# Who adds the two halves of the feature map in a linear-attention and mixture-of-experts kernel: VectorE, or GpSimd in front of its outer products

## The chip, the cores and the metric

The kernel runs on one core of a Trainium2 chip. The metric is the device time of one execution in microseconds (us). Five engines work side by side, each with its own queue, and meet only at semaphores: TensorE (PE, with its weight loads as PEld), VectorE (DVE), ScalarE (ACT), GpSimd (POOL) and SyncE (SP), which issues most DMAs.

## The reference, cut to what matters

One layer on 2048 tokens of width 128: causal linear attention with 16 heads of 8, a layer norm, then a mixture of 8 experts of which each token takes 2, and a second layer norm. The part that the change touches is the feature map, `elu(x) + 1`, on the queries and the keys:

```python
q = jax.nn.elu(q) + 1.0
k = jax.nn.elu(k) + 1.0
kv = jnp.einsum('blhd,blhe->blhde', k, v)
kv_cumsum = jnp.cumsum(kv, axis=1)
k_cumsum = jnp.cumsum(k, axis=1)
out = jnp.einsum('blhd,blhde->blhe', q, kv_cumsum)
normalizer = jnp.clip(jnp.einsum('blhd,blhd->blh', q, k_cumsum), 1e-06, None)
out = out / normalizer[..., None]
```

`elu(x) + 1` is exp(x) for x up to 0 and x + 1 above. It can be written min(exp(x), 1) + relu(x), or exp(-relu(-x)) + relu(x).

## The kernel before, in words

The tokens go through the attention in 16 chunks of 128, in groups of four. The order of the work on each engine is written out by hand: `groups` (line 316) calls each engine's own `step(g, m, route)`, where m runs ahead of or behind the chunk that VectorE works on. The steps of a chunk n are:

- TensorE `project` (558) makes q, k and v into one PSUM bank. ScalarE `inputs` (777) takes them out: Exp of q and k into `eqk`, Relu of q and k into `rqk` (each 128x256, two buffers), a copy of v into `v1`.
- VectorE `features` (956) makes `qk` = min(eqk, 1) + rqk with one instruction, three chunks ahead of the chunk it attends to.
- GpSimd `outer` (453) multiplies v with k into `kv`, 128x1152. Its queue also has the low halves of the expert weights, `w_lo` (487), the powers `root` (466, 471) and the scatters (479), all in the order of `step` (490).
- TensorE `prefix` (561) transposes q into `qT_ps` and forms the running sum within the chunk, three products out of `kv`; `state` (574) and `inter` (581) carry what came before the chunk. ScalarE `copy_qT` (789) takes qT out.
- VectorE `attend` (975) forms `prod` (988) out of the PSUM banks, sums it to `num` (995), adds the part of earlier chunks, divides, and leaves `o`. Between these, at the calls of `between(i)`, it does the routing of the group before.

The routing of a group: `mean_and_variance` (1057, in the gaps of the next group's second chunk) ends with `vare` (1076); GpSimd makes `root` of it; VectorE's `shifts_of` (1079) makes `shift`; ScalarE normalises the rows, TensorE transposes them and forms the logits `lgs`; VectorE's `choose` (1085) picks two experts with some ten small operations (`r_m`, `r_eq`, `r_key`, `ind`, ...); `weigh_and_place` (1116) gives weights and rows (`pe`, `slot`); GpSimd scatters the rows to DRAM. In what follows group 0's routing lies beside chunks 5 to 8 and group 1's beside chunks 9 to 12.

A second stage then goes through 39 tiles of sorted rows, one expert each, and a third stage sums and normalises the result. The change does not touch these.

Of the kernel before, what the change touches and what calls it, by code (L numbers as in the profile page):

```python
# [15 lines left out]
D = 128  # L16
# [66 lines left out]
def build(nc, xT, x, wqkv, wo, rw, rscale, pes, gate_w, lin_w, consts, out):  # L83
# [4 lines left out]
    with ExitStack() as ctx:  # L88
# [354 lines left out]
        def _(pool):  # L443
# [8 lines left out]

            def outer(g, m):

                n, s = GROUP * g + m, m % GROUP
                pool.wait_ge(phi_done, n + 1)
                after(pool, pre_done, 3 * (n - GROUP + 1))
                a = v1[:, n % (2 * GROUP), :].rearrange("p (h e) -> p h e", e=HE).unsqueeze(3).to_broadcast([P, H, HE, HD])
                b = qk[:, s, D:2 * D].rearrange("p (h d) -> p h d", d=HD).unsqueeze(2).to_broadcast([P, H, HE, HD])
                pool.tensor_tensor(kv[:, s, :].rearrange("p (h e d) -> p h e d", e=HE, d=HD), a, b,  # L460
                                   ALU.mult).then_inc(kv_done, 1)
# [28 lines left out]
            def step(g, m, route):  # L490
# [6 lines left out]
                if exists(g, m + 2):  # L497
                    outer(g, m + 2)
# [54 lines left out]
        def _(pe):  # L553
            def project(g, m):
                n = GROUP * g + m
                pe.wait_ge(xT_loaded[m % GROUP], 16 * (g + m // GROUP + 1))
                after(pe, act_in, 3 * n)
                pe.matmul(qkv_ps[:, 0:3 * D], xTs[:, m % GROUP, :], w_qkv[:, :], start=True, stop=True)\  # L558
                  .then_inc(qkv_done, 1)
# [198 lines left out]
            pe.wait_ge(act_in, 3 * CHUNKS)  # L758
# [17 lines left out]
        def _(ac):  # L776
            def inputs(g, m):
# [3 lines left out]
                ac.activation(eqk[:, m % 2, :], qkv_ps[:, 0:2 * D], ACT.Exp).then_inc(act_in, 1)  # L781
# [5 lines left out]
                              ACT.Copy).then_inc(act_in, 1)  # L787

# [147 lines left out]
        def _(ve):  # L936
# [19 lines left out]
            def features(g, m):  # L956

                n, s = GROUP * g + m, m % GROUP
                ve.wait_ge(act_in, 3 * (n + 1))
                after(ve, state_done, n - GROUP + 1)  # L960
                after(ve, kv_done, n - GROUP + 1)
                ve.scalar_tensor_tensor(out=qk[:, s, :], in0=eqk[:, m % 2, :], scalar=1.0, in1=rqk[:, m % 2, :],  # L962
                                        op0=ALU.min, op1=ALU.add).then_inc(phi_done, 1)

# [10 lines left out]
            def attend(g, m, between):  # L975
# [4 lines left out]
                if exists(g, m + 3):  # L980
                    features(g, m + 3)
# [223 lines left out]
            def step(g, m, route):  # L1205
# [9 lines left out]
                else:  # L1215
                    if exists(g, m + 2):
                        features(g, m + 2)
# [172 lines left out]
```

## Time and profile before

| | us |
|---|---|
| median of 3 runs | 206.1 |
| lowest and highest | 204.37 and 206.42 |
| the profiled execution | 205.03 |
| its span | 203.2 |

The profile is of one execution. A row of the timeline has the start in the span, the duration, the engine, the line and the tiles: `out<-in`, and in brackets how long the engine sat idle before it and what ended that. A group by line has the count, the busy time in all, the mean of one in ns and the idle time before. A row of a stage has the busy time of PE, PEld, DVE, ACT and POOL with the number of instructions, then the granted clock of TensorE as a share of full speed (2.4 GHz), the DMA share and GB/s.

### The profile page before, as it was taken

The numbers are of one execution on the slowest core, as the hardware profiler recorded it, in microseconds if no ns is written. First come the engines' busy times: TensorE is split into PE (matmuls) and PEld (weight loads), VectorE is DVE, ScalarE is ACT, GpSimd is POOL, SyncE is SP. The second block draws the span as 40 slices with busy tenths as digits, with TensorE's granted clock in tenths as the row PEclk, the third lists the DMA queues.
The fourth block names the chain that finished last, engine by engine and source line by source line (L and its number), as shares of the span: only waits on it lengthen the run. The fifth ranks groups of instructions, "written<-read, shape, count | busy, mean of one in ns | idle before, by whom it ended". The sixth has DMA issues, their size and how long they took to land.

```text
span 203.2 us, 3404 instructions
## 1 busy us (share of the span) xinstructions
PE 158.2 (78%) x780; PEld 112.3 (55%) x780; DVE 147.4 (73%) x517; ACT 92.1 (45%) x310; POOL 133.6 (66%) x120
## 2 busy tenths in 40 slices
PE   3588999875889858997456988897999999860730
PEld 0245675543556536654444856785788888740520
DVE  0558999999999997799956679763566666513670
ACT  2333556465434562243547443464566666500380
POOL 7484459649954599836704887777777777751760
PEclk9999999999799996799955699999999999998597
DMA  5839700000000000100123113445543321117741
GB/s 148 234 92 313 315 15 18 13 13 13 0 0 15 16 26 15 39 28 15 52 56 91 40 52 94 131 146 146 135 118 109 105 77 55 52 52 209 231 129 52
DMA packets 18626, 17.56 MB, mean 86 GB/s; under 512 B 2880, under 2 KB 16192, under 8 KB 18480
## 3 DMA queue, kind: packets, MB, share of 16 engines
q1 hardware_dynamic: 16304, 12.66, 21.6%
q0 software_dynamic: 2304, 4.69, 7.2%
q8 instruction: 7, 0.11, 0.2%
q14 instruction: 11, 0.09, 0.1%
HBM read 10.62 MB, written 6.73 MB: 85 GB/s over the span
## 4 chain that ended last, share of the span: by engine, by line
PE 35%; DVE 25%; issue 12%; ACT 8%; SPq 7%; DMA 7%; POOL 3%; DVEq 0%; POOLq 0%; ACTq 0%
DVE prod L988 7%; PE bank L736 5%; PE bank L571 4%; DVE num L995 4%; PE bank L558 4%; PE bank L722 3%; ACT junk L815 3%; PE bank L724 3%; PE bank L723 3%; PE bank L744 2%; POOL both L522 2%; DMA pl<-both 2%; ACT rows L823 2%; DMA zin<-zbuf 2%; SPq L394 2%
## 5 line engine op out<-in xcount | busy, mean ns | idle before, releaser
L522 POOL DMA_INDIRECT both<-yout,zin x39 | 37.5, 962 | 11.8 <-issue 9.3
L460 POOL TENSOR_TENSOR kv<-v,qk 128x1152 f32<-128x1152 f32 x16 | 35.0, 2190 | 12.8 <-DVE qk L962 12.8
L479 POOL DMA_INDIRECT zbuf<-rows,slot x32 | 31.3, 979 | 13.0 <-issue 8.6
L571 PE MATMUL bank<-kv,C 128*128 128x432 f32 (+1 forms) x96 | 37.4, 530 | 0.0
L571 PEld LDWEIGHTS bank<-kv,C 128*128 128x128 f32 x96 | 18.8, 211 | 15.2 <-issue 14.1
L736 PE MATMUL bank<-w_l,actT 128*128 x156 | 25.0, 283 | 1.1 <-ACT actT L912 1.1
L736 PEld LDWEIGHTS bank<-w_l,actT 128*128 128x128 f32 x156 | 20.5, 190 | 9.2 <-issue 9.0
L988 DVE TENSOR_TENSOR prod<-bank,qk 128x432 f32<-128x432 f32 (+1 forms) x48 | 24.2, 548 | 1.1 <-PE bank L571 0.9
L1276 DVE COPY yout<-bank 128x128 f32<-128x128 f32 x39 | 11.3, 290 | 16.0 <-PE bank L736 14.9
L995 DVE TENSOR_REDUCE num<-prod 128x144 f32<-128x1152 f32 x16 | 21.6, 1353 | 0.5
L558 PE MATMUL bank<-w_qkv,xTs 128*128 128x384 f32 x32 | 16.9, 615 | 6.1 <-DMA xTs<-in_xT 3.5
L907 ACT ACTIVATE gelu<-bank 128x256 f32<-128x256 f32 x39 | 15.0, 385 | 14.5 <-PE bank L724 14.5
L722 PE MATMUL bank<-w_hi,zin_hi 128*128 x39 | 19.4, 498 | 2.8 <-DVE zin_lo L1261 2.7
L912 ACT COPY actT<-bank 128x256 f32<-128x256 f32 x39 | 14.6, 375 | 13.0 <-PE bank L744 12.6
L1269 DVE SCALAR_TENSOR_TENSOR act<-gelu,zin,bank 128x256 f32<-128x256 f32 x39 | 18.4, 473 | 0.8 <-ACT gelu L907 0.8
L724 PE MATMUL bank<-w_hi,zin_lo 128*128 x39 | 15.9, 408 | 0.0
L723 PE MATMUL bank<-w_lo,zin_hi 128*128 x39 | 15.9, 406 | 0.0
L744 PE MATMUL bank<-C,act 128*128 128x128 f32 x78 | 15.1, 276 | 0.0
L1261 DVE TENSOR_TENSOR zin_lo<-bank,zin_hi 128x128 fp32r<-128x128 f32 x39 | 11.3, 289 | 5.2 <-ACT zin_hi L902 2.3
L962 DVE SCALAR_TENSOR_TENSOR qk<-eqk,rqk 128x256 f32<-128x256 f32 x16 | 11.9, 747 | 3.3 <-ACT v L785 3.1
L781 ACT ACTIVATE eqk<-bank 128x256 f32<-128x256 f32 x16 | 6.2, 385 | 14.0 <-PE bank L558 14.0
L713 PE MATMUL bank<-C,zin 128*128 128x128 f32 x39 | 11.1, 289 | 1.4 <-DMA zin<-zbuf 1.1
(139 smaller groups left out, 320.3 us busy)
## 6 DMA issues: line engine op xcount, KB each, us to landing
zin<-zbuf SPq DMA_DIRECT2D x39, 65.0 KB, 2.1
w_g<-in_gate_w SPq DMA_DIRECT2D x4, 512.0 KB, 5.9
pl<-both SPq DMA_DIRECT2D x8, 256.0 KB, 4.8
xTs<-in_xT SPq DMA_DIRECT2D x16, 64.0 KB, 2.1
w_l<-in_lin_w SPq DMA_DIRECT2D x1, 1024.0 KB, 9.2
out<-pl SPq DMA_DIRECT2D x8, 128.0 KB, 1.8
both<-yout,zin POOLq DMA_INDIRECT x39, 2.3
zbuf<-pads SPq DMA_DIRECT2D x8, 65.0 KB
```

What stands on the lines that cost most here:

```text
L460: pool.tensor_tensor(kv[:, s, :].rearrange("p (h e d) -> p h e d", e=HE, d=HD), a, b, ALU.mult).then_inc(kv_done, 1)
L479: pool.indirect_dma_start(zbuf, bass.IndirectOffsetOnAxis(ap=slot[:, g, r, j:j + 1].bitcast(U32), axis=0), rows[:, GROUP * g + j, r, :], N ...
L522: pool.indirect_dma_start(both, bass.IndirectOffsetOnAxis(ap=zin[:, b, D + 1:D + 2].bitcast(U32), axis=0), yout[:, b, :], None).then_inc(p ...
L558: pe.matmul(qkv_ps[:, 0:3 * D], xTs[:, m % GROUP, :], w_qkv[:, :], start=True, stop=True)\
L571: pe.matmul(pre_ps[b][:, 0:c1 - c0], const("tri"), kv[:, s, c0:c1], start=True, stop=True)\
L722: pe.matmul(g, zin_hi[:, b % 2, :], hi, start=True, stop=False)
L723: pe.matmul(g, zin_hi[:, b % 2, :], lo, start=False, stop=False)
L724: pe.matmul(g, zin_lo[:, b % 2, :], hi, start=False, stop=True).then_inc(gate_done, 1)
L736: mm = pe.matmul(yout_ps(k), actT[:, b % 2, h, :], w_l[:, bass.ds(e * (HB * D) + h * D, D)], start=(h == 0), stop=(h == HB - 1))
L744: mm = pe.transpose(actT_ps[b % 2][:, h * P:(h + 1) * P], act[:, b % 2, h * P:(h + 1) * P], const("ident"))
L988: ve.tensor_tensor(prod[:, h0 * HE * HD:h1 * HE * HD].rearrange("p (h e d) -> p h e d", e=HE, d=HD), pre_ps[b][:, 0:cols].rearrange("p (h ...
L995: ve.tensor_reduce(num[:, :], prod[:, :].rearrange("p (c d) -> p c d", d=HD), AX.X, ALU.add).then_inc(summed, 1)
```

## The change

ScalarE makes relu(-x) into `eqk` where it made exp(x), and after relu(x) and the copy of v a fourth instruction turns `eqk` into exp(-eqk) in place. The minimum is gone, and the sum of the two halves is a plain addition on GpSimd, `features`, issued in front of the same chunk's `outer`. `act_in` counts four per chunk now; TensorE's `project` still goes ahead when the third is done.

```diff
@@ gpsimd
+            def features(g, m):
+
+                n, s = GROUP * g + m, m % GROUP
+                pool.wait_ge(act_in, 4 * (n + 1))
+                after(pool, state_done, n - GROUP + 1)
+                after(pool, kv_done, n - GROUP + 1)
+                after(pool, pre_used, 3 * (n - GROUP + 1))
+                pool.tensor_tensor(qk[:, s, :], eqk[:, m % 2, :], rqk[:, m % 2, :], ALU.add).then_inc(phi_done, 1)
+
...
                 if exists(g, m + 2):
+                    features(g, m + 2)
                     outer(g, m + 2)
@@ tensor
-                after(pe, act_in, 3 * n)
+                after(pe, act_in, 4 * n - 1)
@@ scalar
-                ac.activation(eqk[:, m % 2, :], qkv_ps[:, 0:2 * D], ACT.Exp).then_inc(act_in, 1)
+                ac.activation(eqk[:, m % 2, :], qkv_ps[:, 0:2 * D], ACT.Relu, scale=-1.0).then_inc(act_in, 1)
                 ac.activation(rqk[:, m % 2, :], qkv_ps[:, 0:2 * D], ACT.Relu).then_inc(act_in, 1)
...
+                ac.wait_ge(act_in, 4 * n + 1)
+                ac.activation(eqk[:, m % 2, :], eqk[:, m % 2, :], ACT.Exp, scale=-1.0).then_inc(act_in, 1)
@@ vector
-            def features(g, m):
-
-                n, s = GROUP * g + m, m % GROUP
-                ve.wait_ge(act_in, 3 * (n + 1))
-                after(ve, state_done, n - GROUP + 1)
-                after(ve, kv_done, n - GROUP + 1)
-                ve.scalar_tensor_tensor(out=qk[:, s, :], in0=eqk[:, m % 2, :], scalar=1.0, in1=rqk[:, m % 2, :],
-                                        op0=ALU.min, op1=ALU.add).then_inc(phi_done, 1)
...
-                if exists(g, m + 3):
-                    features(g, m + 3)
                 for b, (h0, h1) in enumerate(HEADS):
```

GpSimd's queue from the root of group 0 to the first scatters, before:

```order
L466 TENSOR_TENSOR root<-vare,C 128x8
L460 TENSOR_TENSOR kv<-v,qk 128x1152
L487 TENSOR_TENSOR w_lo<-w_g,w_hi 128x512 x2
L460 TENSOR_TENSOR kv<-v,qk 128x1152
L487 TENSOR_TENSOR w_lo<-w_g,w_hi 128x512 x2
L460 TENSOR_TENSOR kv<-v,qk 128x1152 x2
L479 DMA zbuf<-rows,slot 18304x130 x2
```

and the same place now:

```order
L475 TENSOR_TENSOR root<-vare,C 128x8
L460 TENSOR_TENSOR qk<-eqk,rqk 128x256
L469 TENSOR_TENSOR kv<-v,qk 128x1152
L496 TENSOR_TENSOR w_lo<-w_g,w_hi 128x512 x2
L460 TENSOR_TENSOR qk<-eqk,rqk 128x256
L469 TENSOR_TENSOR kv<-v,qk 128x1152
L496 TENSOR_TENSOR w_lo<-w_g,w_hi 128x512 x2
L460 TENSOR_TENSOR qk<-eqk,rqk 128x256
L469 TENSOR_TENSOR kv<-v,qk 128x1152
L460 TENSOR_TENSOR qk<-eqk,rqk 128x256
L469 TENSOR_TENSOR kv<-v,qk 128x1152
L488 DMA zbuf<-rows,slot 18304x130 x2
```

The four kv are those of chunks 8 to 11. Each has its feature addition right ahead of it, on the same queue; before, each waited for VectorE's.

ScalarE's queue around the first copy of qT, chunk 4's inputs ahead of it, before:

```order
L781 ACTIVATE eqk<-bank 128x256
L782 ACTIVATE rqk<-bank 128x256
L785 ACTIVATE v<-bank 128x16x8
L793 COPY qT<-bank 128x128
L781 ACTIVATE eqk<-bank 128x256
```

and now:

```order
L791 ACTIVATE eqk<-bank 128x256
L792 ACTIVATE rqk<-bank 128x256
L795 ACTIVATE v<-bank 128x16x8
L799 ACTIVATE eqk<-eqk 128x256
L805 COPY qT<-bank 128x128
L791 ACTIVATE eqk<-bank 128x256
```

One instruction has moved in between the copy of v and the copy of qT; it reads and writes `eqk` in SBUF.

## Rows read from the trace of the kernel before

**Rows 1.** Page, busy time, share of the span and instructions of each engine.

```profile
PE 158.2 (78%) x780; PEld 112.3 (55%) x780; DVE 147.4 (73%) x517; ACT 92.1 (45%) x310; POOL 133.6 (66%) x120
```

**Rows 2.** Busy time by stage, 60 to 70 us; columns as named in the row.

```profile
60.00:70.00 10.00, 9.02 (x44) 6.04 (x44) 9.66 (x35) 5.00 (x22) 4.84 (x4) 1.00 0.04 14
```

**Rows 3.** Groups by line and shape; columns: busy us, mean ns of one, idle before.

```profile
L460 POOL TENSOR_TENSOR kv<-v,qk 128x1152 f32<-128x1152 f32 x16 | 35.0, 2190 | 12.8 <-DVE qk L962 12.8
...
L962 DVE SCALAR_TENSOR_TENSOR qk<-eqk,rqk 128x256 f32<-128x256 f32 x16 | 11.9, 747 | 3.3 <-ACT v L785 3.1
...
L781 ACT ACTIVATE eqk<-bank 128x256 f32<-128x256 f32 x16 | 6.2, 385 | 14.0 <-PE bank L558 14.0
...
L823 ACT ACTIVATE rows<-y,shift,root 128x256 f32<-128x256 f32 x14 | 7.3, 594 | 6.8 <-DVE shift L1082 6.7
...
L544 POOL TENSOR_TENSOR pl<-pl 128x256 f32<-128x256 f32 x3 | 2.3, 758 | 6.2 <-DMA pl<-both 6.2
```

**Rows 4.** Timeline, two features of VectorE; columns: start, duration, engine, line.

```profile
33.42 0.94 DVE L962 SCALAR_TENSOR_TENSOR qk<-eqk,rqk 128x256 f32<-128x256 f32 x1
...
38.33 1.03 DVE L962 SCALAR_TENSOR_TENSOR qk<-eqk,rqk 128x256 f32<-128x256 f32 x1
```

**Rows 5.** Timeline of GpSimd, 31 to 60 us.

```profile
31.58 2.50 POOL L487 TENSOR_TENSOR w_lo<-w_g,w_hi 128x512 fp32r<-128x512 f32 x2
...
43.64 1.66 POOL L466 TENSOR_TENSOR root<-vare,C 128x8 f32<-128x8 f32 x1 [4.57 <-DVE vare L1076]
...
54.62 2.18 POOL L460 TENSOR_TENSOR kv<-v,qk 128x1152 f32<-128x1152 f32 x1
...
58.99 2.18 POOL L460 TENSOR_TENSOR kv<-v,qk 128x1152 f32<-128x1152 f32 x1 [2.18 <-DVE qk L962]
```

**Rows 6.** Timeline of TensorE, first attention chunk.

```profile
18.29 0.51 PE L585 MATMUL bank<-state_m,qT 128*128 128x144 f32 x2 [0.83 <-ACT qT L793]
```

**Rows 7.** Timeline of VectorE, group 0's routing, 43 to 59 us.

```profile
43.45 0.10 DVE L1076 TENSOR_SCALAR vare<-vrel 128x4 f32<-128x4 f32 x1
...
43.78 0.41 DVE L962 SCALAR_TENSOR_TENSOR qk<-eqk,rqk 128x256 f32<-128x256 f32 x1
...
44.11 1.48 DVE L988 TENSOR_TENSOR prod<-bank,qk 128x432 f32<-128x432 f32 x3
...
46.90 0.57 DVE L1082 TENSOR_TENSOR shift<-negm,root 128x4 f32<-128x4 f32 x1
...
52.88 0.17 DVE L1035 TENSOR_REDUCE r_m<-lgs 128x4 f32<-128x32 f32 x1
...
55.06 1.79 DVE L1026 TENSOR_TENSOR ind<-C,r_k 128x32 f32<-128x32 f32 x1
...
57.55 0.19 DVE L1026 TENSOR_TENSOR r_key<-r_eq,C 128x32 f32<-128x32 f32 x1
...
58.83 1.48 DVE L988 TENSOR_TENSOR prod<-bank,qk 128x432 f32<-128x432 f32 x3
```

**Rows 8.** Timeline of VectorE, group 1's routing, 68 to 87 us.

```profile
68.19 0.10 DVE L1076 TENSOR_SCALAR vare<-vrel 128x4 f32<-128x4 f32 x1
...
77.83 1.28 DVE L1026 TENSOR_TENSOR r_eq<-lgs,r_m 128x32 f32<-128x32 f32 x1
...
81.86 0.60 DVE L988 TENSOR_TENSOR prod<-bank,qk 128x432 f32<-128x432 f32 x1
...
86.58 0.22 DVE L1026 TENSOR_TENSOR pe<-pes_b,ind 128x64 f32<-128x64 f32 x1
```

**Rows 9.** Timeline of GpSimd beside it.

```profile
74.73 4.33 POOL L460 TENSOR_TENSOR kv<-v,qk 128x1152 f32<-128x1152 f32 x2
```

**Rows 10.** Timeline of TensorE, two prefix products.

```profile
61.79 2.10 PE L571 MATMUL bank<-kv,C 128*128 128x432 f32 x6
...
79.60 4.05 PE L571 MATMUL bank<-kv,C 128*128 128x432 f32 x6
```

**Rows 11.** Timeline of GpSimd, the last group's first root.

```profile
108.78 1.04 POOL L471 TENSOR_TENSOR root<-vare,C 128x4 f32<-128x4 f32 x1 [7.02 <-DVE vare L1064]
```

More of the change, by code:

```diff
@@ L757, in _ @@
             pe.wait_ge(wl_loaded, 16)
-            pe.wait_ge(act_in, 3 * CHUNKS)
+            pe.wait_ge(act_in, 4 * CHUNKS)
             pe.wait_ge(rank_used, last)
@@ L1215, in step @@
                 else:
-                    if exists(g, m + 2):
-                        features(g, m + 2)
                     if isinstance(g, int) and g == 0 and m == 0:
```

## The prediction, made before the result was known

> **What bounds the kernel now.** I read the page first: no engine is busy all the time, TensorE and VectorE lead with 78% and 73% [rows 1]. So the stage comes next. The busy times by stage show that from about 20 to 100 us, while the sixteen chunks go through the attention, VectorE has work for 9.66 of 10 us and GpSimd for 4.84 [rows 2]: VectorE sets the pace there. Then the groups by shape give the prices [rows 3], and the timelines of VectorE and GpSimd say which of those prices lie on the path [rows 4, 5, 7 to 9]. Last, the end: GpSimd waits 7.02 us for the last chunk's variance and then starts its row of scatters [rows 11]. So what the attention stage gains or loses arrives at the end in full, as long as GpSimd is not late by more than those 7 us. The sum is made against the profiled execution's own 205.0 us (span 203.2), which lies between the lowest and the highest of the three timed runs; their median is 206.1, so the forecast could as well stand 1 us higher.
>
> **What leaves VectorE.** Sixteen additions of 747 ns, 11.9 us [rows 3]. The first four run before VectorE has anything else that is urgent. Of the other twelve an undisturbed one takes 0.41 us and delays the products behind it by 0.33 us (43.78 to 44.11) [rows 7]. Two of those before group 0's variance are disturbed: 0.94 and 1.03 us [rows 4]. The row of GpSimd shows why: its two w_lo subtractions run from 31.58 to 34.08 [rows 5], and the feature that VectorE starts at 33.42 ends at 34.36, one undisturbed duration after them.
>
> So an operation of VectorE that reads two SBUF tiles stands still until GpSimd's running tensor operation is over. The same is seen at the shift of 46.90 (0.57 us for 4 columns) and the ind of 55.06, 1.79 us against kv's end at 56.80 [rows 5, 7]. The products do not stand still: they read a PSUM bank.
>
> The Trainium skill (SBUF — State Buffer, "Who interferes with whom") says that a VectorE instruction with two SBUF inputs contends with any GpSimd instruction that reads SBUF, and that the loser waits for the whole instruction. The w_lo and kv rows agree. The root, a power of 8 columns, does not: it runs from 43.64 to 45.30, and the feature at 43.78 takes its undisturbed 0.41 us inside it [rows 5, 7]. By the rule that feature would have lasted to about 45.7; the measurement decides, and I let the roots block nothing. Whether the new additions of 256 columns block like kv or not like the root, no row here shows. By the rule they do, and that gives the sum below; if they did not, one more small operation would get through ahead of kv 11, and the choice of group 0 would end some 0.4 us earlier (ind follows r_key), 209.2 in place of 209.6.
>
> **What ScalarE gets.** One more 128x256 pass per chunk. The trace has none of this shape and source, so the price lies between 385 ns (128x256 out of PSUM) and 594 ns (128x256 out of SBUF with scale and bias) [rows 3]; I take the lower, about 0.3 us of it before the next operation can start. ScalarE is half idle in the stage [rows 2], which hides it, but for one place: in chunk 0 TensorE waits 0.83 us for the copy of qT [rows 6], and the Exp now stands ahead of that copy. That costs 0.3 us once.
>
> **What GpSimd gets.** Sixteen additions of 128x256 at 758 ns, a shape that the trace has at its end [rows 3], so 12 us. That alone would be covered: chunk 10's kv is over at 56.80, while TensorE only starts on chunk 9's products at 61.79 [rows 5, 10].
>
> What is not covered is where they, and the kv behind them, now run. Before, kv 11 could not start until VectorE had issued feature 11, which it does when the routing of group 0 is chosen: GpSimd waits 2.18 us for it and starts at 58.99 [rows 5]. That wait kept GpSimd quiet during the end of choose, whose ten small operations all read two SBUF tiles. Now GpSimd makes its own features, the inputs are ready, and nothing holds it back. On its queue behind a group's root come features and kv without a gap.
>
> **Group 0**, counted from its variance V0 (43.55 before [rows 7]):
> - V0 comes earlier. Five features lie ahead of it; the first one's time goes to waiting for TensorE's cold products of chunk 1. The others give 0.33 x 4, and the two disturbed ones 0.53 and 0.62 on top: 2.5 us, less the 0.3 of ScalarE: **-2.2**.
> - GpSimd then runs the root (0.09 + 1.66), four times feature, handover and kv (0.76 + 0.09 + 2.19 = 3.04; the 0.09 is an estimate from variance to root) and two pairs of w_lo (2.50): 1.75 + 12.16 + 5.0 = 18.9 us in a row, to V0 + 18.9.
> - The shift stands behind kv 8, which is over at V0 + 4.8 (before, it ended at V0 + 3.9). From there to the maximum of the logits took 5.41 us before (47.47 to 52.88), a chain through ScalarE and TensorE that VectorE cannot shorten: V0 + 10.2 instead of 9.3.
> - Then choose begins while GpSimd has two w_lo, a feature, a kv, a feature and a kv to go. One small operation gets in at each border, as ind did. So the second r_key is free only at V0 + 18.9; from it to chunk 8's products took 1.28 us, 0.33 of it a feature. Those products start at V0 + 19.85; before it was 58.83, V0 + 15.28 [rows 7]. **+4.6**, with +0.5 as the case in which only the longer chain counts, and -1.8 if nothing blocks at all.
>
> **Up to group 1's variance** one more feature goes, **-0.3**. But TensorE now waits some 3 us longer for chunk 7's output. Its prefix products take 2.10 us at 61.79 and 4.05 us at 79.60, [rows 10]; the first is at the full clock (granted 1.00, 2.4 GHz [rows 2]), the second, behind a stretch of waiting, by its duration at the lower level of 1.2 GHz. One slow prefix is 0 to 2 us; I take **+0.5**.
>
> **Group 1**, from its variance V1 (68.29 before [rows 8]): root, feature 12 and kv 12 reach V1 + 4.8, two scatters take 2.5 (kv 13 started at V1 + 6.4, kv 12 without a feature was over at 3.9) [rows 9], features and kv 13 and 14 reach V1 + 13.4. The shift again waits until 4.8, r_eq comes at 10.5 and stands behind feature 14, r_key behind kv 14. From r_eq's end at 79.11 to chunk 12's products at 81.86 it took 2.75 us, 0.33 of it a feature: now V1 + 15.8 against 13.57, **+2.2** (bounds -0.5 and +2.2). Chunk 12's slow products, over at 83.65, were late by 0.7 us for VectorE, which comes later now: **-0.7**. Behind four more scatters (two such pairs, 5.0) feature 15 and kv 15 run from V1 + 18.4 to 21.4, and pe, which reads two SBUF tiles and came 4.7 us after chunk 12's products [rows 8], falls into that: 0 to +1.6. It hangs on all that goes before, so I take **+0.5**.
>
> **Sum:** -2.2 + 4.6 - 0.3 + 0.5 + 2.2 - 0.7 + 0.5 = +4.6, 209.6 us.
>
> **The rivals.**
> - *The additions leave and the blocking does not grow* (other side). Speaks for it: the engine that sets the pace loses 12 operations. Then V0 comes 2.2 earlier, the last four features give 4 x 0.33, the choosing costs what it cost: 205.0 - 3.5 = 201.5. It decides at kv 11: if that still starts behind the choice of group 0, this holds. Against it: nothing in the new queue waits for VectorE there.
> - *Only group 0 collides.* Group 1's order of blocked operations depends on tenths of a microsecond. Then -2.2 + 4.6 - 0.3 - 0.7 = +1.4, 206.4.
> - *Everything collides and TensorE falls to its low clock for long.* The two halves taken at 0.5 stand at 2.0 and 1.6: +7.2, 212.2.
>
> **How the numbers follow.** Forecast 0.53, the faster rival 0.12, only group 0 0.20, everything 0.15. About 1% (2 us) can be told from no change in this kernel. So faster 0.12, within 1% 0.20, slower 0.68. The range reaches from 204.0 to 212.5: it takes in the second rival with 2 us to spare and the third, and leaves out the first. Around the forecast alone it would be 207.5 to 211.5, from the bounds of the blocked terms.
>
> **What would show it.** Right: chunk 4 to 7's products earlier than now by up to 2 us or more; kv 8 to 11 without idle time on GpSimd; r_eq, r_key, ind and rest of group 0 each 0.5 to 2.2 us long, ending with a kv; chunk 8's products near 61 us in place of 58.83; the last root late by 4 to 5 us, and the end with it. Wrong: kv 11 still behind the choice, small operations of 0.2 us beside a running kv, a feature on GpSimd far from 0.76 us, or an end of the tile phase that moves by another amount than the last root.

## The result, and the profile after

The changed kernel takes 209.58 us (median of ten runs, 207.81 to 213.82) beside 206.7 us for the kernel before on the same chip: a ratio of 1.013, 95% interval 1.0079 to 1.0181. It is slower by a little more than 1%. Medians are of all runs, while the ratios and intervals here and below leave out the slower of the two states that executions fall into. The two profiled executions differ by more, 209.27 against 205.03 us, 4.2 us, because the one of before is quick: of the ten runs of that kernel only one took less. The forecast of +4.6 us, to 209.6, was made from that profiled execution; the medians moved by 2.9 us.

Busy time on the page, which answers to [rows 1]:

```profile
PE 158.8 (77%) x780; PEld 114.5 (55%) x780; DVE 143.4 (69%) x501; ACT 96.9 (47%) x326; POOL 145.2 (70%) x136
```

and the two groups of GpSimd and the one of ScalarE that matter, by shape, which answer to [rows 3]:

```profile
L469 POOL TENSOR_TENSOR kv<-v,qk 128x1152 f32<-128x1152 f32 x16 | 34.9, 2181 | 1.3
...
L460 POOL TENSOR_TENSOR qk<-eqk,rqk 128x256 f32<-128x256 f32 x16 | 11.6, 728 | 2.8 <-DVE prod L989 2.1 <-ACT eqk L799 0.7
...
L799 ACT ACTIVATE eqk<-eqk 128x256 f32<-128x256 f32 x16 | 6.9, 432 | 0.0
```

VectorE has 4.0 us of work less, GpSimd 11.6 more, all of it the sixteen additions at 728 ns. In front of the outer products GpSimd idles 1.3 us in all where it idled 12.8: the wait that had kept kv 11 back is gone. The Exp out of SBUF takes 432 ns. GpSimd in group 0's routing, to be laid beside [rows 5]:

```profile
41.38 1.67 POOL L475 TENSOR_TENSOR root<-vare,C 128x8 f32<-128x8 f32 x1 [4.04 <-DVE vare L1077]
43.02 0.72 POOL L460 TENSOR_TENSOR qk<-eqk,rqk 128x256 f32<-128x256 f32 x1
43.82 2.18 POOL L469 TENSOR_TENSOR kv<-v,qk 128x1152 f32<-128x1152 f32 x1
...
53.79 0.73 POOL L460 TENSOR_TENSOR qk<-eqk,rqk 128x256 f32<-128x256 f32 x1
54.60 2.23 POOL L469 TENSOR_TENSOR kv<-v,qk 128x1152 f32<-128x1152 f32 x1
56.80 0.72 POOL L460 TENSOR_TENSOR qk<-eqk,rqk 128x256 f32<-128x256 f32 x1
57.59 2.18 POOL L469 TENSOR_TENSOR kv<-v,qk 128x1152 f32<-128x1152 f32 x1
```

The root starts 0.09 us behind the variance (41.29), and from there to the end of kv 11 at 59.77 nothing is idle. VectorE beside it, which answers to [rows 7]:

```profile
44.30 1.72 DVE L1083 TENSOR_TENSOR shift<-negm,root 128x4 f32<-128x4 f32 x1
...
52.12 0.19 DVE L1036 TENSOR_REDUCE r_m<-lgs 128x4 f32<-128x32 f32 x1 [2.06 <-ACT lgs L850]
...
52.70 1.19 DVE L1027 TENSOR_TENSOR r_key<-r_eq,C 128x32 f32<-128x32 f32 x1
...
54.23 0.34 DVE L1027 TENSOR_TENSOR ind<-C,r_k 128x32 f32<-128x32 f32 x1
...
55.09 1.79 DVE L1027 TENSOR_TENSOR r_eq<-r_rest,r_m 128x32 f32<-128x32 f32 x1
56.92 0.65 DVE L1027 TENSOR_TENSOR r_key<-r_eq,C 128x32 f32<-128x32 f32 x1
...
57.89 1.93 DVE L1027 TENSOR_TENSOR ind<-C,r_k 128x32 f32<-128x32 f32 x1
...
60.03 1.48 DVE L989 TENSOR_TENSOR prod<-bank,qk 128x432 f32<-128x432 f32 x3
```

Read the two together, end against end. The shift, four columns, takes 1.72 us and ends at 46.02, as kv 8 does (43.82 + 2.18 = 46.00). The first r_key ends at 53.89 with the w_lo pair (51.35 + 2.49 = 53.84), the second r_eq at 56.88 with kv 10, the second r_key at 57.57 with the addition of chunk 11, the last ind at 59.82 with kv 11. Each border lets one operation in; what stands next is blocked by the operation behind. Where nothing runs on GpSimd the same operations take 0.15 to 0.19 us. In group 1, to be laid beside [rows 8, 9], r_eq stands behind the end of kv 14, and w behind kv 15:

```profile
79.97 2.18 POOL L469 TENSOR_TENSOR kv<-v,qk 128x1152 f32<-128x1152 f32 x1
...
87.94 2.17 POOL L469 TENSOR_TENSOR kv<-v,qk 128x1152 f32<-128x1152 f32 x1
```

```profile
80.13 2.06 DVE L1027 TENSOR_TENSOR r_eq<-lgs,r_m 128x32 f32<-128x32 f32 x1
...
84.59 1.48 DVE L989 TENSOR_TENSOR prod<-bank,qk 128x432 f32<-128x432 f32 x3
...
88.57 1.56 DVE L1027 TENSOR_TENSOR w<-w,r_elog 128x4 f32<-128x4 f32 x1
```

The stage from 60 to 70 us, which answers to [rows 2], and of TensorE the wait in the first attention chunk [rows 6], a prefix product [rows 10] and the logits of groups 0, 1 and 2:

```profile
60.00:70.00 10.00, 8.81 (x45) 5.92 (x45) 9.68 (x36) 6.13 (x27) 3.00 (x3) 1.00 0.04 14
```

```profile
18.53 0.51 PE L595 MATMUL bank<-state_m,qT 128*128 128x144 f32 x2 [1.13 <-ACT qT L805]
...
50.02 1.84 PE L622 MATMUL bank<-w_r,zT 128*128 128x8 f32 x8 [0.28 <-ACT zT L841]
...
63.30 2.10 PE L581 MATMUL bank<-kv,C 128*128 128x432 f32 x6
...
77.71 1.84 PE L622 MATMUL bank<-w_r,zT 128*128 128x8 f32 x8 [0.20 <-ACT zT L841]
...
102.35 1.84 PE L622 MATMUL bank<-w_r,zT 128*128 128x8 f32 x8
```

TensorE waits 0.3 us longer for qT at the start. The prefix product at 63.30 takes the 2.10 us of the full clock, and the granted clock of the stage is 1.00. The logits took 1.03 us each before the change, here those of group 2:

```profile
99.60 1.03 PE L612 MATMUL bank<-w_r,zT 128*128 128x8 f32 x8 [0.28 <-ACT zT L829]
```

At 1.84 they run at the lower level of 1.2 GHz; the granted clock from 50 to 60 us, where group 0's lie, is 0.66 (before 0.83). And the end, which answers to [rows 11]:

```profile
112.49 1.04 POOL L480 TENSOR_TENSOR root<-vare,C 128x4 f32<-128x4 f32 x1 [8.14 <-DVE vare L1065]
```

The last group's first root is 3.71 us later than before, the end of the span 4.3 us.

### The profile page after: what moved, and what is told of

Read it like the earlier page. It is cut to its first block, busy times and chain, and to the rows that moved or that the text cites. A ratio compares the mean times of both kernels' runs of the same rounds, so it can differ in the third digit from the quotient of the medians.

```text
span 207.5 us, 3432 instructions
## 1 busy us (share of the span) xinstructions
PE 158.8 (77%) x780; PEld 114.5 (55%) x780; DVE 143.4 (69%) x501; ACT 96.9 (47%) x326; POOL 145.2 (70%) x136
## 4 chain that ended last, share of the span: by engine, by line
PE 42%; DVE 22%; ACT 9%; issue 8%; SPq 7%; DMA 7%; POOL 2%; POOLq 0%; DVEq 0%; ACTq 0%
PE bank L581 7%; PE bank L746 6%; PE bank L568 5%; DVE prod L989 4%; PE bank L732 3%; PE bank L734 3%; PE bank L733 3%; ACT rows L835 3%; DMA pl<-both 3%; PE bank L622 3%; PE bank L754 3%; DVE r_eq L1027 2%; DMA zin<-zbuf 2%; DVE num L996 2%; ACT junk L827 2%
## 5 line engine op out<-in xcount | busy, mean ns | idle before, releaser
L581 PE MATMUL bank<-kv,C 128*128 128x432 f32 (+1 forms) x96 | 36.7, 521 | 0.0
L1275 DVE COPY yout<-bank 128x128 f32<-128x128 f32 x39 | 11.3, 291 | 15.6 <-PE bank L746 15.4
L924 ACT COPY actT<-bank 128x256 f32<-128x256 f32 x39 | 14.6, 374 | 12.8 <-PE bank L754 12.3
L733 PE MATMUL bank<-w_lo,zin_hi 128*128 x39 | 15.8, 406 | 0.0
L460 POOL TENSOR_TENSOR qk<-eqk,rqk 128x256 f32<-128x256 f32 x16 | 11.6, 728 | 2.8 <-DVE prod L989 2.1
```

The source lines that it names most:

```text
L581: pe.matmul(pre_ps[b][:, 0:c1 - c0], const("tri"), kv[:, s, c0:c1], start=True, stop=True)\
L733: pe.matmul(g, zin_hi[:, b % 2, :], lo, start=False, stop=False)
```

## The experiments

All times of a stretch are in us. V0 and V1 are the ends of the variances of group 0 and 1. "Choose 0" runs from V0 to chunk 8's products, "weigh 0" from there to V1, "choose 1" from V1 to chunk 12's products, "rest" from there to the last group's first root. They are read from one profiled execution of each kernel. Ratios are to the kernel before on the same chip as that run, whose median there was 206.5 to 207.4 us.

| kernel | V0 | choose 0 | weigh 0 | choose 1 | rest | last root | median, ratio and interval |
|---|---|---|---|---|---|---|---|
| before | 43.55 | 15.28 | 9.46 | 13.57 | 26.92 | 108.78 | 206.7 |
| changed | 41.29 | 18.74 | 8.95 | 15.61 | 27.90 | 112.49 | 209.58, 1.013 (1.0079 to 1.0181) |
| e1_quiet_choose | 41.38 | 15.75 | 10.89 | 14.04 | 28.13 | 110.19 | 208.36, 1.010 (1.0017 to 1.0183) |
| e2_quiet_shift | 41.98 | 19.38 | 11.29 | 15.66 | 26.85 | 115.16 | 213.03, 1.0325 (1.0262 to 1.0388) |
| e3_exp_only | 42.94 | 15.27 | 9.92 | 13.79 | 26.84 | 108.76 | 206.43, 0.9983 (0.9935 to 1.0032) |
| e5_all_gates | 41.60 | 14.92 | 14.11 | 15.56 | 35.34 | 121.53 | 217.76, 1.054 (1.0465 to 1.0614) |
| e7_wlo_early | 42.33 | 17.03 | 8.93 | 15.37 | 27.34 | 111.00 | 211.17, 1.0196 (1.0113 to 1.0278) |
| e8_clear | 41.75 | 17.03 | 8.92 | 14.05 | 29.35 | 111.10 | 211.05, 1.0143 (1.0064 to 1.0223) |
| e9_twice | 41.73 | 19.78 | 10.40 | 14.90 | 28.38 | 115.19 | 215.57, 1.0392 (1.031 to 1.0474) |
| e10_before_clear | 44.00 | 14.23 | 11.10 | 13.79 | 27.48 | 110.60 | 210.56, 1.0069 (0.9978 to 1.016) |
| f1_before_warm | 44.04 | 15.30 | 10.20 | 13.55 | 26.08 | 109.17 | 205.87, 0.9966 (0.9921 to 1.001) |
| f2_after_warm | 42.18 | 18.74 | 11.72 | 15.38 | 26.54 | 114.56 | 211.02, 1.0256 (1.0195 to 1.0317) |
| f3_clear_warm | 41.83 | 15.20 | 8.92 | 13.08 | 29.05 | 108.08 | 205.04, 0.9968 (0.993 to 1.0005) |
| f4_before_clear_warm | 44.57 | 12.43 | 9.88 | 12.46 | 28.25 | 107.59 | 205.26, 0.9964 (0.9922 to 1.0007) |

### Is it ScalarE's fourth pass?

The first theories were L (VectorE's operations with two SBUF inputs stand behind GpSimd's tensor operations), A (ScalarE's fourth pass is the price) and P (GpSimd's load makes its consumers late). e3_exp_only makes the ScalarE half of the change alone: the kernel before with Relu(-x), Relu(x), copy, Exp(-), and the addition still on VectorE.

```diff
-                ve.scalar_tensor_tensor(out=qk[:, s, :], in0=eqk[:, m % 2, :], scalar=1.0, in1=rqk[:, m % 2, :],
-                                        op0=ALU.min, op1=ALU.add).then_inc(phi_done, 1)
+                ve.tensor_tensor(qk[:, s, :], eqk[:, m % 2, :], rqk[:, m % 2, :], ALU.add).then_inc(phi_done, 1)
```

> ScalarE's half of the change alone: relu(-x), relu(x), v and Exp in place as in the changed kernel, but the addition of the two stays on VectorE where it was. Theory L: the kernel before plus 0.3 us for the first copy of qT, 206.5 to 207.5 us, ratio 1.000 to 1.004. Rival A: the fourth pass is the price, so most of the loss stays, 209 to 210 us. Rival P: as L.

206.43 us, a ratio of 0.9983 to the kernel before (0.9935 to 1.0032), and the last root at 108.76 in place of 108.78. A falls: the price is on GpSimd's side.

### Does GpSimd's queue end the choosing?

e1_quiet_choose takes GpSimd out of choose: the additions and kv of chunks 10 and 11 (and 14 and 15) wait for its end.

```diff
+                    if route in (2, 3):
+                        pool.wait_ge(dlog_done, g)
                     features(g, m + 2)
```

> The changed kernel with one wait more: GpSimd holds the features of chunks 10, 11 and 14, 15 back until VectorE has finished choosing for the group (dlog_done). Theory L (VectorE's small operations with two SBUF inputs stand still behind GpSimd's kv and features): from the maximum of the logits to chunk 8's products it takes 7.9 us in the changed kernel; r_eq and r_key still meet w_lo, the rest goes free, so about 4.5 us; group 1's r_eq falls from 2.06 to about 0.2 us. In all 4 to 5.5 us less than the changed kernel, 204 to 205.5 us, ratio to before 0.985 to 0.995. Rival A (ScalarE's fourth pass is the price) and rival P (GpSimd's load makes everything late): a wait more helps nothing, 209 to 211 us.

VectorE of e1_quiet_choose:

```profile
52.20 0.19 DVE L1038 TENSOR_REDUCE r_m<-lgs 128x4 f32<-128x32 f32 x1 [2.05 <-ACT lgs L852]
...
55.73 0.19 DVE L1029 TENSOR_TENSOR ind<-C,r_k 128x32 f32<-128x32 f32 x1
...
57.13 1.70 DVE L991 TENSOR_TENSOR prod<-bank,qk 128x432 f32<-128x432 f32 x3 [0.91 <-PE bank L583]
...
60.86 1.39 DVE L1033 TENSOR_SCALAR r_esum<-r_elog 128x4 f32<-128x4 f32 x1
```

From r_m to the products it takes 4.9 us in place of 7.9, the 3 us that L asks for, and the last ind takes 0.19 in place of 1.93. Of that and group 1's gain the last root gets 2.3 us, the span 1.8 and the median 1.2; the intervals of the two ratios overlap, so the runs by themselves don't tell the two kernels apart. Three things took the rest: chunk 8's products now wait 0.91 us for TensorE; kv 11, moved behind choose, blocks r_esum for 1.39 us; and at chunk 12's products VectorE waits 0.78, 0.83 and 0.29 us for TensorE. So the size in the expectation, 204 to 205.5, was wrong, and a theory C was needed: where the blocking goes, TensorE at its lower clock is late next.

e9_twice asks the other way round. The additions of chunks 10 and 11 are done twice, the first time into a tile that nobody reads, so GpSimd has 1.5 us more to do in choose and no consumer is late for it.

```diff
+                if n in (10, 11):
+                    pool.tensor_tensor(twin[:, n - 10, :], eqk[:, m % 2, :], rqk[:, m % 2, :], ALU.add)
```

> The changed kernel, with the additions of chunks 10 and 11 done twice on GpSimd (the first time into a tile that nothing reads), nothing left out: GpSimd's queue between group 0's w_lo and the end of kv 11 is 1.5 us longer, just where choose runs. Kv 11 would then end at about 61.2 us; TensorE starts on chunk 9's part after that, so no one who reads kv is late. Theory L: the last blocked operation of choose ends with kv 11, so chunk 8's products start 1.5 us later (61.5) and the end comes 1.5 us later: 211.1 us, span 209.0; less (0.5) if one more small operation slips through at the borders that the two more operations make. Rival P (time is lost because kv is late): 209.6, unchanged.

GpSimd and VectorE of e9_twice:

```profile
59.33 2.23 POOL L472 TENSOR_TENSOR kv<-v,qk 128x1152 f32<-128x1152 f32 x1
```

```profile
59.44 2.14 DVE L1118 TENSOR_TENSOR r_dlog<-r_gap,root 128x4 f32<-128x4 f32 x1
...
61.51 1.48 DVE L992 TENSOR_TENSOR prod<-bank,qk 128x432 f32<-128x432 f32 x3
```

Kv 11 ends at 61.56, and r_dlog, an operation of four columns, stands from 59.44 to 61.58 beside it. In the changed kernel kv 11 ended at 59.77 and the products came at 60.03; in e2_quiet_shift at 61.09 and 61.36. The products follow kv 11 by 0.3 us or less in all three, wherever it ends. Counted from V0, kv 11 ends 1.35 us later here, and choose 0 is 1.04 us longer, as three small operations more got through ahead of it, r_dlog being the last one blocked. P is rejected by that: even the prefix products of chunk 9 start only at 65.16, long after kv 11. But the time rose by 6.0 us for 1.5 us of GpSimd's, far above L's 211.1. The last root is 2.7 us later than in the changed kernel; choose 0 makes 1.04 of it and weigh 0 1.45, where VectorE waited 0.61 and 0.66 us for chunk 9's products. The other 3.3 us lie behind the last root, in stages that do the same work in both kernels: the granted clock was 0.86 from 120 to 140 us and 0.91 from 140 to 160, where it was 1.00 in the changed kernel. What lowered it there is not shown. The blocking is where L says; its price at the end is not only the blocked time.

### Is the shift worth freeing?

In e2_quiet_shift kv 8 and kv 12 wait until the shift is done. In e5_all_gates kv 8 waits for the shift, kv 9 for choose, kv 10 for weigh (12 to 14 alike), and the last w_lo pair stands behind kv 11.

```diff
                     features(g, m + 2)
+                    if route in (0, 1, 2):
+                        pool.wait_ge((shift_done, dlog_done, route_done)[route], g)
                     outer(g, m + 2)
```

> The changed kernel with one wait more: GpSimd holds kv 8 and kv 12 (not their features) back until VectorE has made the group's shift. Theory L: the shift falls from 1.7 to about 0.15 us and the logits come about 1.6 us earlier, but the choice of group 0 still ends only with GpSimd's row of features and kv, which ends 0.3 us later than now: 209 to 210 us, ratio 1.01 to 1.016. If the blocked shift and the longer chain to the logits were the price: 1.6 us less in each of two groups, 206 to 207 us. Rivals A and P: no change, 209 to 211 us.

> The changed kernel with GpSimd's kv placed where VectorE reads PSUM: kv 8 and 12 wait for the shift, kv 9 and 13 for the end of choosing, kv 10 and 14 for the group's slots (route_done); features wait for nothing more, and the last two w_lo come behind kv 11. Theory L: the shift and nearly all of the choice go free, VectorE keeps what it gained on chunks 4 to 8 (2.3 us) and loses about 5 us of blocking: 201 to 203 us, ratio 0.972 to 0.983. Rivals A and P: 209 us or more, since kv comes later for TensorE.

Both are far worse than any theory had it, 213.03 and 217.76 us. In e2_quiet_shift the shift takes 0.15 us, V0 to its end 3.16 in place of 4.73, and the logits take 1.03. Of these 2.4 us only 0.95 are left at r_m (V0 + 9.88 in place of 10.83): ScalarE's queue has the passes of chunk 11 ahead of the copy of the logits, they wait for eqk's buffer, and that for chunk 9's addition.

```profile
50.62 0.38 ACT L793 ACTIVATE eqk<-bank 128x256 f32<-128x256 f32 x1 [1.28 <-POOL qk L460]
...
51.63 0.20 ACT L852 COPY lgs<-bank 128x32 f32<-128x32 f32 x1
```

TensorE's logits were over by 50.5, but their copy comes at 51.63, behind the pass that waited 1.28 us for GpSimd. Choose 0 still ends with kv 11, 0.6 us later from V0 than in the changed kernel, as L had it. The larger loss, 2.3 us, is in weigh 0: the granted clock from 60 to 70 us is 0.66, where it was 1.00. In e5_all_gates it is that chain at its worst: an addition queues behind a gated kv, and ScalarE stands still for it 13.6 us in all, with the group's normalising and copies behind.

```profile
L793 ACT ACTIVATE eqk<-bank 128x256 f32<-128x256 f32 x16 | 6.2, 385 | 25.8 <-POOL qk L460 13.6 <-PE bank L570 12.2
```

What it teaches of the change: with the addition on GpSimd, its in-order queue is now also in front of ScalarE and TensorE. A wait put on a kv reaches both.

### Can the queue be cleared without waits?

e7_wlo_early moves the w_lo pairs: three of them one step up, the last behind kv 11. e8_clear also moves two scatters behind kv 14. e10_before_clear has the same two moves in the kernel before.

```diff
-                low = GROUP * g + m - 4
+                low = {(0, 3): 0, (0, 4): 1, (0, 5): 2, (1, 5): 3}.get((g, m), -1)
...
-                if route == 0 and g >= 2:
-                    scatter(g - 2, (1,))
                 if route == 2 and g >= 2:
-                    scatter(g - 2, (2, 3))
+                    scatter(g - 2, (1, 2, 3))
```

> The changed kernel, with the w_lo subtractions at other places of GpSimd's queue: the first three pairs one step earlier each (behind kv 5, 6 and 7, so before group 0's variance), the last pair behind kv 11. Nothing is left out. Behind group 0's variance V0 the queue is then root and four times feature and kv, 13.9 us in place of 18.5. Theory L (VectorE's operations with two SBUF inputs stand behind GpSimd's tensor operations): the shift is blocked by kv 8 as before, r_m at V0 + 10.8, the last blocked one of choose ends with kv 11 at V0 + 13.9, chunk 8's products at V0 + 15.2 (in the changed kernel V0 + 18.7), up to 0.7 lost in weigh beside the last w_lo pair; sum -3: 206.6 us, 205.8 to 207.4. Theory C (what remains after the first experiment is TensorE at its low clock: blocking that goes comes back as VectorE's waits for TensorE): choose is 3 us shorter all the same, but chunk 8's products then wait 1 to 2 us for prefix products of 3 to 4 us: 208 to 208.5. Rival P (GpSimd's load as such makes kv late): GpSimd does the same work, 209.6.

> The kernel of the run before, and the two scatters that stood behind kv 12 in group 1's routing (and in those after it) moved behind kv 14, in front of the other four. Nothing is left out. Theory L: as there in group 0; in group 1 features and kv 12 to 14 are over at V1 + 10.9, just as choose begins at V1 + 10.5, so that r_eq stands for 0.4 us at most, and chunk 12's products start at V1 + 13.6 in place of 15.6: another -2.0, 204.6 us, 203.6 to 205.6, below the kernel before. Theory C: the gain of group 1 comes back in waits for TensorE's prefix of 3 to 4 us: 207 to 208. Rival P: 209.6.

> The kernel before the change (min and add on VectorE), with the w_lo pairs and the scatters moved as in e8_clear. Nothing is left out. It says what the order of GpSimd's queue is worth without the change, and so whether the change pays once its collisions are gone. Theory L: in group 0 the ind that stood 1.6 us behind kv 10 is free; the features of 0.94 and 1.03 us move to where w_lo now runs (two or three features still blocked); group 1 loses its blocked operations too: -1.5 to -3, 204.5 us, 203.5 to 205.5. Theory C: 206 to 207. If L holds and the ready features are worth their 0.33 us each, e8_clear ends 1 to 2 us below this one; if they end within 0.5 us, VectorE's relief is lost to something else.

In e7_wlo_early choose 0 is 1.7 us shorter, not 3.5. The expectation had overlooked that kv 11 now ends at 55.9, before choose does, so that the w_lo pair behind it blocks in its turn:

```profile
55.87 2.48 POOL L496 TENSOR_TENSOR w_lo<-w_g,w_hi 128x512 fp32r<-128x512 f32 x2
```

```profile
55.99 1.19 DVE L1099 SCALAR_TENSOR_TENSOR r_rest<-ind,lgs 128x32 f32<-128x32 f32 x1
...
57.47 0.93 DVE L1027 TENSOR_TENSOR r_eq<-r_rest,r_m 128x32 f32<-128x32 f32 x1
```

In e8_clear group 1's choose is free from end to end, its ind takes 0.19 us, and choose 1 falls from 15.6 to 14.05. But then VectorE waits for TensorE, 0.78, 0.83 and 0.28 us at chunk 12's products. e10_before_clear shows it most plainly. VectorE and TensorE there:

```profile
54.26 0.19 DVE L1024 TENSOR_TENSOR ind<-C,r_k 128x32 f32<-128x32 f32 x1
...
58.23 0.61 DVE L986 TENSOR_TENSOR prod<-bank,qk 128x432 f32<-128x432 f32 x1 [1.72 <-PE bank L569]
59.67 1.12 DVE L986 TENSOR_TENSOR prod<-bank,qk 128x432 f32<-128x432 f32 x2 [0.83 <-PE bank L569]
```

```profile
56.54 3.75 PE L569 MATMUL bank<-kv,C 128*128 128x432 f32 x6
```

The ind that stood for 1.79 us takes 0.19 [rows 7], VectorE is ready at 56.5, and then waits 1.72 and 0.83 us for prefix products that take 3.75 us; at the full clock they take 2.10 [rows 10]. None of the three is faster than the kernel before (ratios 1.0196, 1.0143 and 1.0069, the last with an interval from 0.9978). C gained, and L's figures for the end (206.6, 204.6 and 204.5) fell.

### What is left of it at the full clock?

The last four kernels give TensorE eleven matmuls more in the step that turns and routes groups 0 to 2, where it waits for ScalarE. Nothing reads their results. f1 is the kernel before with them, f2 the changed one, f3 and f4 those two with the queue cleared as above, but with the last w_lo pair in group 2's routing.

```diff
+            def fill(k, to):
+                for i in range(k):
+                    pe.matmul(to, const("ident"), const("tri"), start=i == 0, stop=i == k - 1, skip_group_check=True)
...
+                    if exists(g, m - 1):
+                        pe.wait_ge(state_used, GROUP * g + m)
+                        fill(9, B[5][:, 256:256 + P])
                     pe.wait_ge(qT_done, GROUP * g + m if exists(g, m - 1) else CHUNKS)
```

Nine of them go to spare columns of the bank that holds the running state, and that changes what these four kernels compute: the output moves, and with it the expert that a token is sent to. So they are read up to the last root; their medians hold a slightly different second stage (from the last root to the end of the span 94.0 to 95.7 us, before 94.4). The Trainium skill (PSUM — Partial Sum Buffer, "The four PSUM rules") says that the first matmul of an accumulation clears the marks of its entire bank, so that a later product without that flag overwrites in place of adding. That would explain the moved output; no run here tests it.

> The kernel before, and eleven matmuls of 128x128 more on TensorE in the step that turns and routes a group (groups 0 to 2), whose results nothing reads: nine after the projection, where TensorE is idle for 2 to 3 us, one behind the logits and one behind the transpose of o. Nothing is left out. They are there to keep the granted clock up where it fell. Theory C (what takes the place of blocked time is TensorE at its low clock): the granted clock from 50 to 60, 70 to 80 and 80 to 90 us rises from 0.83, 0.87 and 0.79 to 0.95 or more; VectorE's waits behind the choosing (0.91 for lgs, 0.27, 0.35 and 0.76 for products, 0.97 for y) go: 2 to 2.5 us, 204.5 us. If the clock was never the price: 206.7, unchanged, or up to 207.5 where the extra matmuls stand in the way.

> The changed kernel with the same eleven matmuls. Nothing is left out. Theory L (blocking is the price, the clock only adds): logits take 1.03 us in place of 1.84 in every group, but the choosing of groups 0 and 1 still ends with kv 11 and kv 14, so only group 2 gains (1.1) and up to 0.4 elsewhere: 208.1 us, 3 to 4 us above f1_before_warm. Theory C (the clock is the price of the change): the difference between this run and f1_before_warm shrinks below 1 us or turns negative, as group 0's variance is 2.2 us earlier here.

> The changed kernel with the eleven matmuls, with the scatters of e8_clear and with the w_lo pairs as there but for the last one, which now stands in group 2's routing (in e7_wlo_early and e8_clear it stood behind kv 11, and so still inside choose). Nothing is left out. Theories L and C together (a freed choose pays once TensorE is at its full clock): r_m at V0 + 10.0, kv 11 over at V0 + 13.9, chunk 8's products at V0 + 15 in place of 18.7; group 1: products of chunk 12 at V1 + 13.2 in place of 15.6; group 2 1.1 earlier; 0.5 lost to w_lo ahead of V0: 203 us, 202 to 204.5. L without C: 204.5 would be reached by e8_clear's order alone, which it was not. If something else holds the end: 207 or more.

> The kernel before with the matmuls of f1_before_warm and the queue order of f3_clear_warm. Nothing is left out. In e10_before_clear VectorE waited 1.72, 0.83 and 0.45 us for TensorE at chunk 8's products; theory C: those go, chunk 8's products at V0 + 12.5 in place of 15.3, chunk 12's at V1 + 13 in place of 13.6: 202.5 us, 201.5 to 204. If the change pays once collisions and the clock are out of the way, f3_clear_warm lies 1 us or more below this run; if the additions on GpSimd cost as much as they give, the two agree within 1 us.

f1_before_warm didn't do what C had: the granted clock rose to 1.00 from 50 to 60 and from 70 to 80 us, but only to 0.83 from 80 to 90, and from 60 to 70 us it fell from 1.00 to 0.83. Its 205.87 us is a ratio of 0.9966 (0.9921 to 1.001), no difference that the runs can tell.

f2_after_warm settles the main term. TensorE, GpSimd and VectorE of it:

```profile
50.88 1.03 PE L626 MATMUL bank<-w_r,zT 128*128 128x8 f32 x8 [0.27 <-ACT zT L850]
```

```profile
58.42 2.23 POOL L469 TENSOR_TENSOR kv<-v,qk 128x1152 f32<-128x1152 f32 x1
```

```profile
55.50 2.22 DVE L1108 SCALAR_TENSOR_TENSOR r_rest<-ind,lgs 128x32 f32<-128x32 f32 x1
...
58.95 1.75 DVE L1036 TENSOR_TENSOR ind<-C,r_k 128x32 f32<-128x32 f32 x1
...
60.92 1.48 DVE L998 TENSOR_TENSOR prod<-bank,qk 128x432 f32<-128x432 f32 x3
```

The logits are at 1.03 us and r_m comes 0.8 us earlier, at V0 + 10.0. The products still come at V0 + 18.74, to the hundredth where they came in the changed kernel: r_rest and the last ind now stand behind kv 10 and kv 11. So in group 0 the queue sets the end of choose, not TensorE. f2 is 5.2 us above f1 (211.02 and 205.87), where C had allowed 1 and L 3 to 4. Choose 0 and choose 1 make +3.4 and +1.8 us of it, V0 -1.9; another +1.5 is in weigh 0, at a granted clock from 60 to 70 us of 0.56 in f2 and 0.83 in f1, so the clock has a share in it. C, as the main cause of the change's price, is rejected; as the reason why freed time doesn't reach the end it stands, with the window of f2 that follows:

```profile
50.00:60.00 10.00, 6.83 (x35) 4.50 (x33) 8.60 (x17) 2.43 (x9) 9.77 (x8) 0.93 0.01 2
60.00:70.00 10.00, 8.24 (x29) 5.60 (x30) 7.45 (x27) 3.76 (x17) 2.71 (x3) 0.56 0.04 13
```

The extra matmuls held the clock in choose (0.93, in the changed kernel 0.66), and it fell right behind it: TensorE had waited 2.60 us for o, which VectorE makes between the blocked operations, and VectorE then waited 1.65 and 0.83 us for chunk 9's products.

f3_clear_warm reaches V0 + 15.2 and V1 + 13.1, where L and C together had 15 and 13.2; its 205.04 us lies above their 202 to 204.5. It has chunk 13's products at 83.68, 7.1 us ahead of the changed kernel, and the granted clock is 1.00 from 30 to 90 us. Then it loses some 2.5 us in group 2 (rest 29.05, in f2 26.54), to its own moves: the root stands 1.2 us behind two scatters, and the last w_lo pair comes right behind it and blocks the shift.

```profile
91.21 2.47 POOL L496 TENSOR_TENSOR w_lo<-w_g,w_hi 128x512 fp32r<-128x512 f32 x2
```

```profile
91.26 2.45 DVE L1090 TENSOR_TENSOR shift<-negm,root 128x4 f32<-128x4 f32 x1 [0.20 <-POOL root L475]
```

f4_before_clear_warm has choose 0 at 12.43, 2.9 below the kernel before, and chunk 12's pe stands for 2.91 us, to the end of kv 15. Kv 15 ran only from 83.05 to 85.23; ahead of it was a scatter:

```profile
82.41 2.91 DVE L1033 TENSOR_TENSOR pe<-pes_b,ind 128x64 f32<-128x64 f32 x1
```

```profile
82.06 0.96 POOL L479 DMA_INDIRECT zbuf<-rows,slot  x1 [0.30 <-issue]
```

f4's 205.26 us, too, lies above what was expected, 201.5 to 204. The two end together: 205.04 and 205.26 us, last roots at 108.08 and 107.59. Against the kernel before they are 0.9968 and 0.9964, with intervals up to 1.0005 and 1.0007: no difference that the runs can tell. But e8_clear and e10_before_clear, which have neither the extra matmuls nor the last w_lo pair at that place, took 211.05 and 210.56 us: with the queue cleared, those two together are worth 5 to 6 us. With the collisions of groups 0 and 1 gone and the clock held in choose, the change is worth about nothing either way, as far as these two kernels show. A version with neither of the two left-over collisions, and with extra matmuls that leave the state alone, was not tried.

## Why the forecast held, and where its steps missed

| step | forecast | measured |
|---|---|---|
| group 0's variance earlier | -2.2 | -2.26 |
| group 0, variance to chunk 8's products | +4.6 | +3.46 |
| up to group 1's variance | -0.3 + 0.5 | -0.51 |
| group 1, variance to chunk 12's products | +2.2 | +2.04 |
| chunk 12 | -0.7 + 0.5 | -0.15 |
| from there to the last root | 0 | +1.13 |
| last root to the end of the span | 0 | +0.59 |
| sum | +4.6 | +4.3 |

The first rows are differences of the two timelines: 41.29 - 43.55; 18.74 - 15.28; and so on down to 112.49 - 108.78 = +3.71 at the last root. The sum came out near by errors against each other: -1.1 and -0.7 up to group 1's variance, +1.1 and +0.6 behind chunk 13. The +0.6 is in stages that do the same work as before; the granted clock from 110 to 120 us was 0.59 where it was 0.76. And that 209.6 stands beside a median of 209.58 is luck: the forecast started from a quick execution of the kernel before, and the medians moved by 2.9 us, not by 4.6.

- **What leaves VectorE.** Right in size: V0 at 41.29, 2.26 us earlier. Two readings were off. Chunk 1's products are not cold, they take 2.10 us in both kernels (from 19.39 and 19.63), as at the full clock; VectorE waits 0.34 us for them because they start late. And the feature of 33.42 ends 0.28 us behind the w_lo pair, not a whole 0.41.
- **ScalarE.** Right. The Exp took 0.43 us, inside the bounds of 0.385 and 0.594; at the start TensorE waits 1.13 us for qT where it waited 0.83, the 0.3 of the text; the rest is hidden, as e3_exp_only says.
- **GpSimd's queue.** Right: 18.5 us from V0 to the end of kv 11 with no gap, where the text had 18.9; the addition takes 0.728 us against 0.758.
- **Group 0's choose.** The mechanism held (e1, e9, f2); the term was too large by 1.1 us. "The second r_key is free only at V0 + 18.9" is the sentence that missed. One operation more got in, the r_rest at 54.60, just as kv 10 started, so the operation that stood behind kv 11 was the last ind and not r_key, and only three short ones came after it. The text had priced such a slip at 0.4 us, in the case that the additions do not block; they do block, and it came all the same.
- **Do additions of 256 columns block?** Yes: ind ends with the addition of chunk 10 (0.34 us), r_key with that of chunk 11 (0.65). The Trainium skill's rule (SBUF — State Buffer, "Who interferes with whom") holds for them. The root of [rows 5] stays the row that doesn't follow it.
- **TensorE's clock.** The step that failed as told: "One slow prefix is 0 to 2 us", up to group 1's variance. There was none, and the granted clock from 60 to 70 us is 1.00 as before. The clock fell at the logits instead, in all three groups, 1.84 us in place of 1.03. In groups 0 and 1 that cost nothing or 0.2, because choose ended with kv 11 and kv 14 anyhow (f2: 18.74 and 15.38). In group 2, which has no kv behind it, it is bare: with a later wait of 1.65 for y, where it was 0.97, it makes the +1.13 that the sum didn't have.
- **Group 1's choose.** Right within 0.2, V1 + 15.6 for 15.8, but not in its order. With the logits at 1.84 us r_eq comes at V1 + 11.15 in place of 10.5; the addition of chunk 14 is over by then, and r_eq itself stands 2.06 us behind kv 14. R_key, which the text had there, takes 0.19.
- **Chunk 12.** The sum of its two terms was right (-0.2, measured -0.15) by luck, as both were too small. The waits for TensorE that went away were 0.27, 0.35 and 0.76 us, not 0.7 in all; and the operation that kv 15 blocked was w, not pe, for 1.56 us in place of 0.15.
- **The faster rival** needed kv 11 behind the choice of group 0. It started at 57.59, before the choice was made. In e1, which holds it back (and chunk 10's too), the last root came 2.3 us earlier and the median fell by 1.2, not by the 8 us that lay between the two cases. So its price, 201.5, looks too low: it took what VectorE gains as gained at the end.
- **The signs.** Kv 8 to 11 without a gap came, and chunk 8's products at 60.03 (near 61); the last root is late by 3.7 us, not 4 to 5. In choose of group 0 r_key, r_eq, r_key and the last ind are long, but the first r_eq and r_rest take 0.23 and 0.19 us, and some end with an addition or with w_lo, not with a kv. One of the text's own signs of being wrong came as well: the end moved by 4.3 us and the last root by 3.71.

## What to carry to other kernels

Moving an operation off the busiest engine also moves its waits. Here GpSimd's wait for VectorE's feature was what kept GpSimd quiet while VectorE ended the choosing with small operations on two SBUF tiles; look for what an accidental wait protects before removing it. A blocked operation is recognised in a timeline by its end, which falls together with the end of another engine's operation, and by its duration, several times that of its kind elsewhere. And before clearing such a collision, ask who is next: TensorE, idle meanwhile, may be at its lower clock, and then less arrives at the end than was freed.

## What the runs showed of the hardware that was not expected

- An operation of VectorE with a single SBUF input was blocked too: r_esum in e1_quiet_choose, four columns and a scalar, took 1.39 us beside kv 11, elsewhere 0.16. The Trainium skill (SBUF — State Buffer, "Who interferes with whom") lists tensor_scalar among those that can take the shared ports; the row agrees.
- Whether GpSimd's scatters block is open. The two-input operations of choose of group 1 in e8_clear take 0.15 to 0.19 us beside scatters at 78.47 and 79.83. But the pe of f4_before_clear_warm, elsewhere 0.22 us, had started 0.64 us ahead of kv 15 and was not over. And in the kernel before, skip, a tensor_scalar of 128x8 with one SBUF input, takes 0.42 us and ends at 96.68, with the scatter that ends at 96.71; in f3_clear_warm it takes 0.17, also beside a scatter.
- TensorE's clock goes with its wait ahead of the choosing, but not by that wait alone. In group 0 of the changed kernel, e1, e7, e8 and e9 TensorE idled 2.83 or 2.85 us for the normalised rows, and the logits 1.4 us later took 1.61 to 1.85 us; before, and in e2, e3 and e10, it idled 1.63 to 2.04 us and they took 1.03 to 1.06. So in group 0 the 0.8 us by which kv 8 delays the shift (4.73 in place of 3.92 from V0) seems to come a second time as the clock. But in group 1 of e7 the logits took 1.03 us behind 2.85 us of waiting, and in group 1 of e10 1.84 us behind 2.05. What decides is open.
- 1.5 us of work added to GpSimd (e9_twice) moved the last root by 2.7 us and the end of the span by 6.0. More than half of the price came in stages that the added work does not touch, at a lower granted clock.
